# The tail of a two-layer attention kernel: the last four gates turned in float32 on TensorE, the last outs over five banks, the last two films in fused halves

### What is the reference?

```python
xn = layer_norm(x) * ln_w + ln_b
q = softmax_over_features(xn @ Wq + bq)          # per head
k = softmax_over_tokens(xn @ Wk + bk, masked)    # per head
v = (xn @ Wv + bv) * mask
att = einsum("bnhd,bnhl->bhdl", k, v)
y = einsum("bnhd,bhdl->bnhl", q, att)
scale, shift = split(silu(emb) @ W_emb + b_emb)
h = (layer_norm(y) * ln2_w + ln2_b) * (1 + scale) + shift
x = x + silu(h) @ W_out + b_out
```

### What does the change do?

The last four gates (items 28 to 31, before: 30 and 31) are turned by TensorE in float32, copied once by ScalarE into float32 tiles (space of layer 0's weights), and multiplied with the unsplit float32 out weights: 4 float32 matmuls in place of 12 float16 ones. No halves are made of them. The outs of items 25 to 31 rotate over five PSUM banks. For items 30 and 31 GpSimd no longer normalises `y`: VectorE computes `(y_n - mean) * a` and `* rstd + b`, each as two fused instructions of 256 elements. The film shifts of items 28 and 29 go from VectorE to GpSimd. `y_neg`, the negated mean of `y`, is no longer made for any item; GpSimd subtracts the mean. `x_offset` comes two places earlier on VectorE from step 21 on. The orders of the tail change on all engines. Left out below: the new order of ScalarE's tail but for its end, the removal of `turned_g_low`, and names of semaphores.

```diff
@@ -50,11 +50,11 @@
     N = T * D
     W = 3 * D
     LAST = B * L
-    SCALE_ON_DVE, SHIFT_ON_DVE = LAST - 2, LAST - 4
-    ASIDE = (LAST - 3, LAST - 1)
+    SCALE_ON_DVE, SHIFT_ON_DVE = LAST - 2, LAST - 2
+    LAST_OUTS = LAST - 7
     X_VAR_ON_DVE = 4
     EARLY = 4
-    LATE = LAST - 2
+    LATE = LAST - 4
     X_GROUPS = tuple((i, 1) for i in range(4)) + tuple((i, 2) for i in range(4, B, 2))
     BANK = 512
     assert T == 2 and C == 2 and L == 2
...
@@ -136,6 +136,7 @@
         h = pair("h", [P, N])
         g_hi, g_lo = pair("g_hi", [P, N], F16), pair("g_lo", [P, N], F16)
         gt_hi, gt_lo = pair("gt_hi", [P, N], F16), pair("gt_lo", [P, N], F16)
+        gt = [w_raw[0][:, i * N:(i + 1) * N] for i in range(2)]
 
 
         ps_k = bank("ps_k")
...
@@ -246,7 +247,8 @@
                                         film_ab[p][:, D:2 * D].unsqueeze(1).to_broadcast([P, T, D]), ALU.add)
 
         def out_bank(a):
-            return ps_k[:, :] if a.index in ASIDE else ps_eo[:, :]
+            late = (ps_eo[:, :], ps_k[:, :], ps_eq[:, :], ps_y[:, 0:BANK], ps_y[:, BANK:2 * BANK])
+            return late[(a.index - LAST_OUTS) % len(late)] if a.index >= LAST_OUTS else ps_eo[:, :]
 
         def by_token(tile):
             return tile.rearrange("p (t f) -> p t f", t=T)
@@ -411,8 +413,9 @@
                 if s == 24:
                     store_film_rows(1)
                 do(store, item(s, 18))
-                do(turn_g_high, item(s, 13))
-                do(turn_g_low, item(s, 13))
+                if s - 13 < LATE:
+                    do(turn_g_high, item(s, 13))
+                    do(turn_g_low, item(s, 13))
                 do(turn_z_high, item(s, 6))
                 do(turn_z_low, item(s, 6))
 
...
@@ -544,12 +547,13 @@
                         act.wait_ge(qv_done[t], j - 1)
                 nc.scalar.activation(zt_hi[p][:, :], ps_g[:, :], ACT.Identity, bias=z_plus[:, 0:1]).then_inc(zt_hi_made, 1)
 
-            def turned_g_high(a):
-
-                j, p = a.index, a.parity
+            def turned_g(a):
+
+                j = a.index
                 act.wait_ge(g_turned, j - LATE + 1)
-                act.wait_ge(o_done, j - 1)
-                nc.scalar.activation(gt_hi[p][:, :], turned_g_bank(a), ACT.Copy, scale=G_SCALE).then_inc(gt_hi_made, 1)
+                if j - 2 >= LATE:
+                    act.wait_ge(o_done, j - 1)
+                nc.scalar.activation(gt[a.parity], turned_g_bank(a), ACT.Copy, scale=G_SCALE * W_SCALE).then_inc(gt_made, 1)
 
             def exp_k(a):
 
...
-                v_masked(at(31), 0)
+                g_high(at(27))
                 exp_k_turned(at(31))
-                g_high(at(27))
                 half_tanh(at(28))
                 exp_q(at(31))
-                g_high(at(28))
                 exp_q_turned(at(31))
                 half_tanh(at(29))
-                g_high(at(29))
+                turned_g(at(28))
+                turned_g(at(29))
                 half_tanh(at(30))
                 half_tanh(at(31))
-                turned_g_high(at(30))
-                turned_g_high(at(31))
+                turned_g(at(30))
+                turned_g(at(31))
...
@@ -889,8 +893,8 @@
 
                     pool.wait_ge(*scaled(j - 2))
                 for t in range(T):
-                    last = pool.tensor_scalar(part(y_z[p], t), part(y_n[p], t), y_neg[p][:, t:t + 1],
-                                              y_rstd[p][:, t:t + 1], ALU.add, ALU.mult)
+                    last = pool.tensor_scalar(part(y_z[p], t), part(y_n[p], t), y_mv[p][:, 3 * t:3 * t + 1],
+                                              y_rstd[p][:, t:t + 1], ALU.subtract, ALU.mult)
                 last.then_inc(y_z_ready, 1)
 
             def film_scale(a):
@@ -992,26 +996,26 @@
             def last_steps():
 
                 x_power(at(31))
+                film_shift(at(25))
                 y_power(at(26))
                 normalise_y(at(26))
-                film_shift(at(25))
+                film_scale(at(26))
                 y_power(at(27))
-                film_scale(at(26))
+                film_shift(at(26))
                 normalise_y(at(27))
-                film_shift(at(26))
+                y_power(at(28))
                 film_scale(at(27))
                 film_shift(at(27))
-                y_power(at(28))
                 normalise_y(at(28))
                 film_scale(at(28))
-                add_out_bias(at(31))
+                film_shift(at(28))
                 y_power(at(29))
                 normalise_y(at(29))
                 film_scale(at(29))
+                film_shift(at(29))
                 y_power(at(30))
-                normalise_y(at(30))
+                add_out_bias(at(31))
                 y_power(at(31))
-                normalise_y(at(31))
 
             first_steps()
             for s in range(10, 32):
...
@@ -1342,6 +1339,9 @@
 
                 j, p = a.index, a.parity
                 dve.wait_ge(y_bn, j + 1)
+                if not a.first_two:
+
+                    dve.wait_ge(y_z_ready, j - 1)
                 for t in range(T):
                     last = vec.bn_aggr(y_mv[p][:, 3 * t:3 * t + 2], y_stats[p][:, 6 * t:6 * t + 6])
                 last.then_inc(y_stats_ready, 1)
@@ -1352,8 +1352,7 @@
                 dve.wait_ge(y_stats_ready, j + 1)
                 if not a.first_two:
 
-                    dve.wait_ge(y_z_ready, j - 1)
-                vec.tensor_scalar(y_neg[p][:, :], y_mv[p][:, 0:3 * T:3], -1.0, None, ALU.mult)
+                    dve.wait_ge(y_rstd_ready, j - 1)
                 vec.tensor_reduce(y_ve[p][:, :], y_mv[p][:, :].rearrange("p (t k) -> p t k", k=3)[:, :, 1:3], AX_X, ALU.add)\
                    .then_inc(y_ve_ready, 1)
 
@@ -1361,18 +1360,25 @@
 
                 if a.index >= SCALE_ON_DVE:
                     j, p = a.index, a.parity
-                    dve.wait_ge(y_z_ready, j + 1)
+                    dve.wait_ge(y_stats_ready, j + 1)
                     dve.wait_ge(film_ab_in[p], 8 * (j - p) + 16)
                     dve.wait_ge(*shifted(j - 2))
-                    film_scale_of(a, vec).then_inc(h_half_late, 1)
+                    for t in range(T):
+                        last = vec.scalar_tensor_tensor(part(h_half[p], t), part(y_n[p], t), y_mv[p][:, 3 * t:3 * t + 1],
+                                                        film_ab[p][:, 0:D], ALU.subtract, ALU.mult)
+                    last.then_inc(h_half_late, 1)
 
             def film_shift(a):
 
                 if a.index >= SHIFT_ON_DVE:
                     j, p = a.index, a.parity
                     dve.wait_ge(*scaled(j))
+                    dve.wait_ge(y_rstd_ready, j + 1)
                     dve.wait_ge(g_ready, j - 1)
-                    film_shift_of(a, vec).then_inc(h_late, 1)
+                    for t in range(T):
+                        last = vec.scalar_tensor_tensor(part(h[p], t), part(h_half[p], t), y_rstd[p][:, t:t + 1],
+                                                        film_ab[p][:, D:2 * D], ALU.mult, ALU.add)
+                    last.then_inc(h_late, 1)
 
             def gate(a):
 
@@ -1526,6 +1532,8 @@
 
                 do(att_scale, item(s, 5))
                 do(y_variance, item(s, 6))
+                if s > B + 4:
+                    do(x_offset, item(s, 1))
                 if s == 8:
                     k_weights(1)
                 if s == 22:
@@ -1534,7 +1542,8 @@
                     film_columns(1)
                 do(gate, item(s, 8))
                 do(q_maximum, item(s, 4))
-                do(x_offset, item(s, 1))
+                if s <= B + 4:
+                    do(x_offset, item(s, 1))
                 if s == 8:
                     qv_bias_row(1)
                 do(residual, item(s, 10))
@@ -1554,42 +1563,36 @@
 
             def last_steps():
 
-                film_shift(at(28))
+                gate(at(27))
                 y_variance(at(29))
-                gate(at(27))
+                att_scale(at(30))
                 q_maximum(at(31))
-                att_scale(at(30))
+                g_low(at(27))
                 q_shift(at(31))
-                g_low(at(27))
+                y_sums(at(30))
+                att_scale(at(31))
+                y_divide(at(30))
+                gate(at(28))
+                y_statistics(at(30))
                 residual(at(25))
-                att_scale(at(31))
-                gate(at(28))
-                y_sums(at(30))
-                film_shift(at(29))
-                y_divide(at(30))
-                g_low(at(28))
-                y_statistics(at(30))
+                y_aggregate(at(30))
+                gate(at(29))
+                y_sums(at(31))
+                y_variance(at(30))
+                film_scale(at(30))
+                y_divide(at(31))
+                film_shift(at(30))
+                y_statistics(at(31))
+                y_aggregate(at(31))
+                gate(at(30))
+                y_variance(at(31))
```

(116 more changed lines are left out.)

### What did one profiled run look like?

How to read it: one execution, slowest core, us unless ns; L and a number is a source line. 1 busy time by engine, 2 the same in 40 slices (tenths; PEclk the granted TensorE clock), 3 DMA queues, 4 the chain that set the end, 5 groups by cost and what they waited for, 6 DMA issues and landing times.

```text
span 282.6 us, 8947 instructions
## 1 busy us (share of the span) xinstructions
PE 263.6 (93%) x2772; PEld 189.7 (67%) x2772; DVE 264.9 (94%) x872; ACT 217.9 (77%) x497; POOL 217.1 (77%) x294
## 2 busy tenths in 40 slices
PE   3889999999999999999999999999999999999665
PEld 2346767666777577777777767777777777776543
DVE  3679999999999998999999999999999999999983
ACT  1557987886787789887799989999999999797320
POOL 1056589999999999999999888888988886694230
PEclk9999999999999999999999999999999999999979
DMA  6995358974956887566559764595575699977863
GB/s 221 372 336 145 80 129 163 187 124 100 183 115 130 133 132 111 95 132 78 132 124 127 146 119 115 109 154 115 133 119 122 138 164 156 157 166 173 177 187 113
DMA packets 84929, 41.77 MB, mean 148 GB/s; under 512 B 65617, under 2 KB 79121, under 8 KB 84882
## 3 DMA queue, kind: packets, MB, share of 16 engines
q1 hardware_dynamic: 77794, 33.07, 62.1%
q10 hardware_dynamic: 7088, 8.13, 9.4%
HBM read 21.68 MB, written 4.29 MB: 92 GB/s over the span
## 4 chain that ended last, share of the span: by engine, by line
POOL 32%; PE 32%; issue 17%; DVE 8%; DMA 7%; ACT 2%; POOLq 1%; ACTq 0%; DVEq 0%; SPq 0%
PE ps_qv L1777 11%; POOL y_z L892 7%; POOL h_half L240 6%; POOL x_all L923 5%; PE ps_k L1758 5%; POOL h L245 4%; POOL y_rstd L867 4%; PE ps_eo L1812 4%; PE ps_y L1904 4%; POOL x_rstd L858 3%; PE ps_eq L1857 2%; DMA m_row<-mask_rows 2%; DMA x_all<-in_x 2%; DMA mask_rows<-m_add 2%; PE ps_eo L1795 2%
## 5 line engine op out<-in xcount | busy, mean ns | idle before, releaser
L1777 PE MATMUL ps_qv<-w_hi,zt_hi 128*128 128x512 f16 x128 | 48.8, 381 | 0.6 <-DVE q_sub L1273 0.5
L1777 PE MATMUL ps_qv<-w_hi,zt_lo 128*128 128x512 f16 x128 | 48.5, 379 | 0.0
L1777 PE MATMUL ps_qv<-w_lo,zt_hi 128*128 128x512 f16 x128 | 48.5, 379 | 0.0
L923 POOL TENSOR_TENSOR x_all<-x_all,row_b 128x512 f32<-128x512 f32 x32 | 41.2, 1289 | 0.3 <-ACT z L522 0.2
L867 POOL TENSOR_TENSOR y_rstd<-y_ve,neg_half 128x2 f32<-128x2 f32 x32 | 22.5, 703 | 24.0 <-DVE y_ve L1357 24.0
L892 POOL TENSOR_SCALAR y_z<-y_n,y_neg,y_rstd 128x256 f32<-128x256 f32 x64 | 37.3, 591 | 2.9
L240 POOL TENSOR_TENSOR h_half<-y_z,film_ab 128x512 f32<-128x512 f32 x30 | 38.3, 1278 | 0.2
L858 POOL TENSOR_TENSOR x_rstd<-x_ve,neg_half 128x2 f32<-128x2 f32 x32 | 24.1, 753 | 17.7 <-DVE x_ve L235 15.8
L245 POOL TENSOR_TENSOR h<-h_half,film_ab 128x512 f32<-128x512 f32 x28 | 35.8, 1277 | 0.2
L1758 PE MATMUL ps_k<-zt_hi,w_hi 128*128 128x256 f16 x128 | 34.9, 273 | 0.7 <-DMA zt_hi<-z_hi 0.5
L563 ACT ACTIVATE ek<-k_neg,k_neg_max 128x256 f32<-128x256 f32 x64 | 31.9, 501 | 4.5 <-DVE k_neg_max L1228 4.1
(11 more groups left out here) (118 smaller groups left out, 696.9 us busy)
## 6 DMA issues: line engine op xcount, KB each, us to landing
film_ab<-film_rows SPq DMA_DIRECT2D x32, 256.0 KB, 3.5
m_row<-mask_rows SPq DMA_DIRECT2D x32, 128.0 KB, 3.7
out<-x_all SPq DMA_DIRECT2D x16, 256.0 KB, 3.1
x_all<-in_x ACTq DMA_DIRECT2D x6, 512.0 KB, 5.7
wemb<-in_w_emb ACTq DMA_DIRECT2D x8, 256.0 KB, 5.0
x_all<-in_x ACTq DMA_DIRECT2D x4, 256.0 KB, 5.2
w_raw<-in_w_in ACTq DMA_DIRECT2D x1, 768.0 KB, 5.6
w_raw<-in_w_in SPq DMA_DIRECT2D x1, 512.0 KB, 6.6
```

Of the source, the lines that this page charges most:

```text
L923: pool.tensor_tensor(by_token(sequence_of(a)), by_token(sequence_of(a)), row_b[a.layer][:, bo:bo + D].unsqueeze(1).to_broadcast([P, T, D]) ...
L1777: last = mm(part(ps_qv, t, BANK), zz[p][:, (t * C + c) * P:(t * C + c + 1) * P], w[l][:, c * W + D:(c + 1) * W], start=(n == 0), stop=(n = ...
```

### How fast was the old version?

| what | value |
|---|---|
| device time, median of 3 runs | 284.26 us (283.45 to 284.73) |
| device time of the profiled execution | 284.62 us |
| span of the profiled execution | 282.6 us |
| TensorE matmul busy | 263.6 us, 93% |
| VectorE busy | 264.9 us, 94% |
| ScalarE busy | 217.9 us, 77% |
| GpSimd busy | 217.1 us, 77% |
| granted TensorE clock, mean | 0.994 of full |
| last residual (VectorE) | from 279.28 us, 0.69 us long |

### What happened to the run time?

Change in run time: +9.2%.

The changed kernel took 310.72 us (median of 4 runs, 309.16 to 311.51) against 284.41 us for the kernel before: 1.092 times as long, with a 95% interval of 1.087 to 1.098. The time did not go where the change was aimed. These are lines of the changed kernel's page: busy time, GpSimd's busy share and the granted clock by slice, the chain of waits by engine, and two groups of instructions (after the bar: busy us, mean ns of one; then the idle time before).

A forecast was written before the change was run, and what follows sets the result against it. The prediction took TensorE as the steady-state limit and sought the gain in the chain behind the last projection: 2.0 + 0.8 - 0.2 = 2.6 us less, so 281.6 us, range 279.8 to 283.6.

The forecast's parts named there:

- give VectorE slack and little time: Steady state: dropping `y_neg` and moving `x_offset` earlier would gain little, as TensorE's work per item stays the same.
- worst case: Tail: four float32 outs queue and item 31's attention waits behind gate 28's turn, eating the gain and ending at 285 us.
- the limit: Steady state, 240 to 250 us: TensorE busy for all 10.00 us, VectorE for 9.88.
- The tail came out nearly as summed: Behind the last projection: gate 31 2.0 us earlier, chain behind it 0.8 less, stores 0.2 against; 2.6 us less.
- Gate 31 was forecast 2.0 us earlier: Tail: GpSimd gives only rstd for item 31 and halves of items 28 and 29 go, so its gate comes 2.0 us earlier.
- A float32 out was taken at 1.8 us: Tail behind gate 31: each of two float32 outs of 4 x 256 columns costs 1.8 us, at most 2.2.
- The stores, priced at 0.2 us: End of the kernel: six stores crowd into the last microseconds, costing 0.2 us.
- The feared fall of the clock: Tail: float32 outs 28 to 31 take twice 2.2 us each if the granted clock falls as in out 29.

### Why was the prediction wrong?

**The main cause.** The change replaced add by subtract in one GpSimd instruction, the normalisation of `y` (`(y - mean) * rstd` with both scalars taken from SBUF, 256 elements a partition). That took the instruction from a median of 557 to 1220 ns, twice for every item. With nothing but this operation swapped in the kernel before, scalar and tiles unmoved, the kernel went from 283.12 to 314.11 us; with the scalar read from the new place but still added, it stayed at 283.20; and with the whole change made but the add kept, it took 280.26. So the rest of the change, taken together, lost no time. Nor does TensorE's clock account for the loss: from 180 to 240 us the changed kernel had a granted clock of 1.00, and an item still took 8.28 us in place of 7.56.

**The step that failed.** The prediction said that the missing `y_neg` and the earlier `x_offset` "give VectorE slack and little time". It looked at what VectorE no longer does (a median of 0.16 us an item) and put the other end of the same edit, the GpSimd instruction that now subtracts the mean, at nothing, without giving a reason. Its worst case looked at the tail alone and came to 285 us. The term that was missing is 1.33 us of GpSimd an item (2.43 in place of 1.10 us for the pair).

**Why so much of it reached the end.** The prediction called TensorE the limit, from a stretch in the last layer where GpSimd was busy for 6.79 of 10 us. For the kernel as a whole that left GpSimd out: from 80 to 140 us, in layer 0, it was busy for 57.52 of 60 us, beside TensorE's 59.10. There an item (item 6) took 7.43 us from its `y_rstd` to the next (82.23 to 89.66 us) and takes 8.88 us after (90.46 to 99.34), 1.45 more: 1.34 from the normalisations, 0.43 from the film instruction `h_half`, which now lies beside an instruction of VectorE, less 0.31 at `x_ve`, which no longer does. In layer 1 an item went from 7.56 to 8.28 us, as GpSimd's idle 0.90 us an item was used up first and `x_ve` became 0.3 us longer. By the end of layer 0 the changed kernel was 20.2 us late (`y_rstd` of item 15 at 172.45 in place of 152.22 us), by item 31 30.2 us (298.48 in place of 268.30); the new tail behind that point is 3.6 us shorter, which leaves the 26.6 us by which the two profiled spans differ (309.2 and 282.6), and the medians 26.3. What GpSimd did late, ScalarE, VectorE and TensorE got late: VectorE waited 17.7 us in total for GpSimd's `x_rstd`, where it had waited 0.8.

**What was right.** The tail came out nearly as summed, once the subtract was out of the way; this is read from the kernel with the whole change but the add kept. Gate 31 was forecast 2.0 us earlier and was 2.76 (273.40 to 270.64). From that gate's end to the end of the last residual the forecast was 5.05 us in place of 5.9; it was 4.9 (271.33 to 276.23). A float32 out was taken at 1.8 us and took 1.73. The stores, priced at 0.2 us, cost nothing: 2.6 us from the last residual to the end of the span, as before. The two profiled spans differ by 3.8 us (282.6 and 278.8); the medians give 2.9 us less (283.12 to 280.26) where 2.6 was forecast. The feared fall of the clock went the other way. In the kernel before TensorE stood idle for 2.6 us ahead of its turn of gate 30 (272.15 us), and the granted clock was 0.50, the lower level (1.2 GHz), from 273.15 to 275.70 us, where out 29 took 2.56 us against the 1.49 us of out 31 at full clock; with the new tail and the add kept the rows from 268 to 276 us show 1.00. That the missing `y_neg` itself brings little was not tested with the add, as no such kernel leaves the negation out. With the slow subtract its removal gained nothing: the kernel without `y_neg`, which has one more wait on VectorE, took 316.08 us, the one that still makes it 314.11.

**What stays open.** Why GpSimd takes longer for a subtract was not tried, nor whether other GpSimd instructions do. The effects of the two parts of the change do not quite add up either. The profiled span of the kernel with only the negated mean removed is 314.3 us, 5.1 more than the changed kernel's, where the pair with the add differs by 3.8 (by the medians 5.4 and 2.9, in part from different sessions). Of this 1.3 us, 0.9 lies behind the last `y_rstd`: that kernel still normalises item 31 on GpSimd with the slow subtract and needs 15.2 us from there to the end, where the kernel before needed 14.3. No run separates the remaining 0.4 us; the place of `x_offset` is one candidate.

### What carries over to other kernels?

A rewrite that is algebraically the same and has the same form is not the same price on GpSimd: before an `add` of a negated value becomes a `subtract`, look at the duration of one such instruction in a trace. Making the negated value on VectorE for 0.16 us saved 1.33 us an item on GpSimd here, and negating in place in the tile that already holds it took as little time (283.20 us in all). Before calling one engine the limit, read every stretch: GpSimd was busy for 96% of a stretch of 60 us in one layer and 83% in the other, and with the subtract an item became about 1.4 us longer in the first and 0.7 in the second.

### What did the runs show of the hardware?

- GpSimd's `tensor_scalar` on 128x256 float32 with two scalars from SBUF takes a median of 553 to 557 ns with (add, mult) or (mult, add), and 1219 to 1223 ns with (subtract, mult) or (mult, subtract); each of the two forms with mult first was run once. Where the scalar lies (a tile of its own, or every third element of a tile that VectorE also writes) made no difference: 553 against 557 ns.
- Some instructions of VectorE and GpSimd are longer where they lie side by side. VectorE's `z_low` (tile `z_lo`), which reads two SBUF tiles, has a median of 660 ns in the kernel before and 1103 ns in the changed one, where the new spacing lays it beside GpSimd's film instruction. In the timeline of the changed kernel, layer 0:

```profile
113.33 1.17 DVE L1206 SCALAR_TENSOR_TENSOR z_lo<-z,z_hi 128x512 f16<-128x512 f32 x1
113.90 1.73 POOL L241 TENSOR_TENSOR h_half<-y_z,film_ab 128x512 f32<-128x512 f32 x1
```

  `h_half` takes 1.27 us where `z_low` does not lie beside it, so in layer 0 this added up to 0.46 us an item on GpSimd to the 1.33 of the subtract. In the kernel before `z_low` lay beside shorter instructions: in item 6 `x_ve` took 0.51 us there (87.93 us), and takes 0.19 in the changed kernel (97.92 us), so part of this was gained back. The Trainium skill ("SBUF — State Buffer", Who interferes with whom) says that a VectorE instruction with two SBUF inputs contends with a GpSimd instruction that reads SBUF, through a shared read interface. The rows agree, with 1.17 in place of 0.66 us and 1.73 in place of 1.27 us (the start of `z_low` also lies beside GpSimd's `x_all`, 112.67 to 113.94 us, another reader of SBUF); no run took the overlap away by itself.
- The float32 out of an item (128x512, four matmuls of 256 columns, 8 records) took 1.73 us at full clock, against 1.49 us for the twelve float16 matmuls of the kernel before at its last out, also at full clock: leaving out the halves costs TensorE 0.24 us an out, and saves the making and turning of them.
